# Last stage of a fused two-layer network: key steps and denominators in other slots, reciprocals spread as high and low rows, a fourth gelu buffer

### What does this kernel compute?

```python
# attention, per group of 8 channels; qkv and agg side by side, N = 4096 pixels
q, k = relu(q), relu(k)
kv  = einsum('bgnd,bgne->bgde', k, concat([v, 1]))       # keys x values, and key sums
out = einsum('bgnd,bgde->bgne', q, kv)
out = out[..., :8] / (out[..., 8:] + 1e-15)              # numerators / denominators
x   = x + batch_norm(conv1x1(out, w_proj))
# experts: t = layernorm(x), E = 8, hidden size 128
w   = top2(softmax(t @ router_w.T)), normalised
x   = x + t + sum_e w[:, e] * (gelu(t @ w1[e] + b1[e]) @ w2[e] + b2[e])
```

### What was edited?

- The products down run LAG = 4 units behind, with four buffers each of `hid` and `scaled` (`hid_scaled` grows by two chunks); `finish` moves to the slots 8k + 3, the stores and the loads of the residual by one slot. The ring of normalised tokens has 11 chunks in place of 12, and some constants are staged in `X`, to make room.
- Key steps of images 2 and on: four turns in slots 35 to 38, the other twelve in 47 to 58, products one slot behind each; relus in slots 54 to 61, `key_matrices` in slot 61. The sums move to bank 3, the turned gates to bank 7.
- DEN = 0: denominators in slots 0 and 1. On DVE both denominators now come before the second half reciprocal, and the reciprocals are split into a high part rounded to fp32r and a low part (`split_reciprocal`). `cast` spreads both with fp32r products, high and then low, for two chunks each.

```diff
-    LAG, RING, GATES = 3, 12, 5
+    LAG, RING, GATES = 4, 11, 5
...
-        hid_scaled = sb("hid_scaled", [128, 6 * CH])
+        hid_scaled = sb("hid_scaled", [128, 8 * CH])
...
-        den, rec = sb("den", [128, CH]), two("rec", [128, CH])
-        rows = den
         fix = two("fix", [128, CH])
+        den = [sb("den", [128, CH]), fix[1]]
+        rows = den[0]
+        rech1, recl1 = sb("rech1", [128, CH], F32R), sb("recl1", [128, CH], F32R)
...
-        hid, scaled = [[chunk(hid_scaled, j * 3 + k) for k in range(3)] for j in range(2)]
+        hid, scaled = [[chunk(hid_scaled, j * 4 + k) for k in range(4)] for j in range(2)]
...
+        rech, recl = [norm.high[0], rech1], [norm.parts[0], recl1]
...
-        hid_bank, moe_bank, turned = lambda n: bank(n % 2), lambda m: bank(2 if m % 2 else 4), bank(3)
+        hid_bank, moe_bank, turned = lambda n: bank(n % 2), lambda m: bank(2 if m % 2 else 4), bank(7)
         pair_bank, y_bank, stat = ps[:, 6 * CH:8 * CH], bank(5), bank(5)
         early = lambda b: b < 2
-        kv = lambda b, s: bank(4 if early(b) else 7)[:, s * 256:s * 256 + 129]
+        kv = lambda b, s: bank(4 if early(b) else 3)[:, s * 256:s * 256 + 129]
         key_bank = lambda b, u, j: bank(u % 2 * 2 + j if early(b) else 5 + j)
         side = lambda b, u: u % 2 if early(b) else 0
-        keys_from = lambda b: (0, 22)[b] if early(b) else KEYS
+        def key_at(b, i):
+
+            if early(b):
+                u = i - (0, 22)[b]
+                return u if 0 <= u < KVS else None
+            return KEY_SLOTS.index(i) if i in KEY_SLOTS else None
+
...
-        DEN, NUM, CAST, PROJECT, MEANS, CENTRE = 2, 4, 6, 9, 25, 28
-        INVERT, SCALE, LOGITS, TURN_LOGITS, EXP, KEYS, RELU = 36, 40, 43, 46, 49, 47, 58
+        DEN, NUM, CAST, PROJECT, MEANS, CENTRE = 0, 4, 6, 9, 25, 28
+        INVERT, SCALE, LOGITS, TURN_LOGITS, EXP, RELU = 36, 40, 43, 46, 49, 54
+        KEY_SLOTS, KEY_MATRICES = (35, 36, 37, 38) + tuple(range(47, 59)), 61
...
-                        if b >= 0 and i in (19, 35, 51):
-                            store(b, (i - 19) // 16)
-                        if b + 2 < B and 1 <= i - keys_from(b + 2) <= 8:
-                            load_keys(b + 2, i - keys_from(b + 2) + 7)
-                        if b + 2 < B and 9 <= i - keys_from(b + 2) <= 16:
-                            load_queries(b + 2, i - keys_from(b + 2) - 9)
+                        if b >= 0 and i in (20, 36, 52):
+                            store(b, (i - 20) // 16)
+                        turned_key = key_at(b + 2, i - 1) if b + 2 < B else None
+                        if turned_key is not None and turned_key < 8:
+                            load_keys(b + 2, turned_key + 8)
...
                         pe.wait_ge(den_done, b * 2 + 2)
+                        if b:
+                            pe.wait_ge(gates_act, b * 2)
...
                 def cast(b, p, s):
                     if p == 0:
-                        pe.wait_ge(rec_done, (b * 2 + s + 1) * 2)
+                        pe.wait_ge(rec_done, (b * 2 + s + 1) * 4)
                     if s == 0:
                         pe.wait_ge(num_done, (b * PAIRS + p) * 2 + 2)
                     else:
                         pe.wait_ge(att_done, (b * PAIRS + p) * 2 + 1)
-                    for r in range(2):
-                        c = 2 * p + r
-                        nc.tensor.matmul(bank(6 + r), sel[on(c % 4), c // 4, :], rec[s][on(c % 4), :], start=True, stop=True).then_inc(cast_pe, 1)
+                    for half in range(2):
+                        values = (rech, recl)[half][s]
+                        for r in range(2):
+                            c = 2 * p + r
+                            last = nc.tensor.matmul(bank(6 + r), sel[on(c % 4), c // 4, :], values[on(c % 4), :],
+                                                    start=(half == 0), stop=(half == 1))
+                    last.then_inc(cast_pe, 2)

                 def project(b, c):
...
                     if u == 0 and not early(b):
+                        pe.wait_ge(norm.std_act, norm.at[1] + b - 1 + 2)
+                    if KEY_SLOTS[u] == 47 and not early(b):
...
                 def keys(b, i):
-                    u = i - keys_from(b)
-                    if 0 <= u < KVS:
-                        turn(b, u)
-                    if 0 < u <= KVS:
-                        products(b, u - 1)
+                    if key_at(b, i) is not None:
+                        turn(b, key_at(b, i))
+                    if key_at(b, i - 1) is not None:
+                        products(b, key_at(b, i - 1))
...
-                    if n < 3:
+                    if n < 4:
                         act.wait_ge(kv_pe, 2 * KVS)
-                    if n >= 3:
-                        act.wait_ge(scaled_done, n - 2)
-                    nc.scalar.activation(hid[n % 3][:, :], hid_bank(n), ACT.Gelu, bias=b1[:, n % E:n % E + 1]).then_inc(hid_done, 1)
+                    if n >= 4:
+                        act.wait_ge(scaled_done, n - 3)
+                    nc.scalar.activation(hid[n % 4][:, :], hid_bank(n), ACT.Gelu, bias=b1[:, n % E:n % E + 1]).then_inc(hid_done, 1)
...
-                    if i < 2:
-                        relu(b, 6 + i)
...
                 def denominator(b, s):
                     dve.wait_ge(den_pe, b * 2 + s + 1)
-                    nc.vector.tensor_scalar(den[:, :], bank(5 + s), eps_a[:, :], None, ALU.add).then_inc(den_done, 1)
+                    nc.vector.tensor_scalar(den[s][:, :], bank(5 + s), eps_a[:, :], None, ALU.add).then_inc(den_done, 1)
                     dve.wait_ge(den_done, b * 2 + s + 1)

                 def reciprocal(b, s, h):

+                    half = slice(h * CH // 2, (h + 1) * CH // 2)
+                    nc.vector.reciprocal(den[s][:, half], den[s][:, half]).then_inc(rec_done, 1)
+                    dve.wait_ge(rec_done, (b * 2 + s) * 4 + h + 1)
+
+                def split_reciprocal(b, s):
                     if b:
                         dve.wait_ge(cast_pe, b * 4 * PAIRS)
-                    half = slice(h * CH // 2, (h + 1) * CH // 2)
-                    nc.vector.reciprocal(rec[s][:, half], den[:, half]).then_inc(rec_done, 1)
-                    dve.wait_ge(rec_done, (b * 2 + s) * 2 + h + 1)
+                    nc.vector.tensor_copy(rech[s][:, :], den[s][:, :]).then_inc(rec_done, 1)
+                    dve.wait_ge(rec_done, (b * 2 + s) * 4 + 3)
+                    nc.vector.tensor_tensor(recl[s][:, :], den[s][:, :], rech[s][:, :].bitcast(F32), ALU.subtract).then_inc(rec_done, 1)
+                    dve.wait_ge(rec_done, (b * 2 + s) * 4 + 4)

                 def weighted(b, p, s):
                     n = (b * PAIRS + p) * 2 + s
...
                     if i == DEN + 2:
+                        denominator(b, 1)
                         reciprocal(b, 0, 1)
-                        denominator(b, 1)
-                    if i == DEN + 3 or i == DEN + 4:
-                        reciprocal(b, 1, i - DEN - 3)
+                    if i == DEN + 3:
+                        split_reciprocal(b, 0)
+                        reciprocal(b, 1, 0)
+                    if i == DEN + 4:
+                        reciprocal(b, 1, 1)
+                        split_reciprocal(b, 1)
                     if pair_at(i, CAST):
...
-                        if n >= E and n % E == 2:
+                        if n >= E and n % E == 3:
...
-                        if b + 2 < B and i == UNITS - 1:
+                        if b + 2 < B and i == KEY_MATRICES:
```

More of the change, by code:

```diff
@@ L316, in scale, with tile_tables @@
                                                 op0=ALU.mult, op1=ALU.mult, accum_out=total(c)).then_inc(self.out_done, 1)
-def tile_tables(nc, ctx, tag):
+def tile_tables(nc, ctx, tag, stage=None):
     sb = lambda name, shape, dt=F32: ctx.enter_context(nc.sbuf_tensor(tag + name, shape, dt))
     ones, sign = sb("ones", [128, 48]), sb("sign", [128, 2])
-    back32, back = sb("back32", [128, 2, 128]), sb("back", [128, 2, 128], F32R)
+    back32 = sb("back32", [128, 2, 128]) if stage is None else stage
+    back = sb("back", [128, 2, 128], F32R)
     return (ones, back, sign), back32, [(ones[:, :], "tile_ones"), (sign[:, :], "tile_sign"), (back32[:, :, :], "tile_back")]
@@ L1805, in _ @@
                             load_gates(b, (i + 6) // 2)
-                        if b >= 1 and i == 3:
+                        if b >= 1 and i == 4:
                             store(b - 1, PAIRS - 1)
-                        if 0 <= b + 1 < B and i == 4:
+                        if 0 <= b + 1 < B and i == 5:
                             load_x2(b + 1)
@@ L1859, in down @@
                     pe.wait_ge(scaled_done, n + 1)
-                    nc.tensor.matmul(moe_bank(n // E), w2[:, e, :], scaled[n % 3][:, :], start=False, stop=(e == E - 1)).then_inc(moe_pe, 1)
```

(7 more changed lines are left out.)

19 lines of the change are left out of this document (11 added, 8 removed).

### What did one profiled run look like?

One profiled execution on the slowest core, in us unless ns is written; L12 is line 12 of the kernel. 1 busy time (PEld: TensorE's weight loads), 2 busy tenths in 40 slices (PEclk: granted clock), 3 DMA queues, 4 the chain that ended last, 5 costly groups with the idle time before them and its releaser, 6 DMA issues. The chain is left out here.

```text
span 3372.5 us, 65666 instructions
## 1 busy us (share of the span) xinstructions
PE 2998.9 (89%) x26308; PEld 1662.9 (49%) x26308; DVE 1694.6 (50%) x2317; ACT 1509.2 (45%) x2275; POOL 854.8 (25%) x694
## 2 busy tenths in 40 slices
PE   6796837999999867999996869999999999999989
PEld 1293214555555434656654425546464645546455
DVE  6732865777775321111112255655565646556475
ACT  4423614677776531121213434545454545545434
POOL 3603502444444311111110112121312122121222
PEclk7686758999999868999997889999999999999999
DMA  5626742144444227777766444646455564646344
GB/s 194 240 40 218 296 190 89 75 153 156 156 156 158 107 103 185 216 208 216 207 182 237 125 145 153 233 140 225 148 193 192 176 200 159 216 144 223 108 147 159
DMA packets 233869, 579.30 MB, mean 172 GB/s; under 512 B 38444, under 2 KB 105260, under 8 KB 225068
## 3 DMA queue, kind: packets, MB, share of 16 engines
q1 hardware_dynamic: 233684, 576.88, 51.4%
HBM read 383.86 MB, written 192.94 MB: 171 GB/s over the span
## 5 line engine op out<-in xcount | busy, mean ns | idle before, releaser
L2162 DVE TENSOR_TENSOR d_hid_scaled<-d_hid_scaled,d_gate 128x512 f32<-128x512 f32 x512 | 401.9, 797 | 436.1 <-PE d_ps L1860 265.6
L1860 PE MATMUL d_ps<-d_hid_scaled,d_w 128*128 128x512 f32 x1024 | 524.6, 594 | 4.5 <-DVE d_hid_scaled L2162 4.5
L1558 PE MATMUL c_ps<-c_pad,c_weight 32*32 32x512 f32 x13824 | 474.8, 602 | 28.9 <-ACT c_pad L1510 18.2
L2029 ACT ACTIVATE d_hid_scaled<-d_ps,d_b 128x512 f32<-128x512 f32 x512 | 349.3, 687 | 327.2 <-PE d_ps L1848 320.5
L1558 PEld LDWEIGHTS c_ps<-c_pad,c_weight 32*32 32x32 f32 x13824 | 287.1, 103 | 216.7 <-issue 132.0
L1846 PE MATMUL d_ps<-d_tnh,d_w1h 128*128 128x512 f32 x512 | 318.3, 622 | 19.7 <-ACT d_hid_scaled L2029 19.0
L2114 POOL CAST d_tnh<-d_TN 128x512 fp32r<-128x512 f32 x64 | 47.3, 739 | 856.5 <-PE d_ps L1848 819.3
L1189 PE MATMUL b_ps<-b_hid,b_w2s 128*128 128x512 f32 x512 | 260.4, 593 | 0.0
L1619 DVE COPY c_pad<-c_P 128x1024 f32<-128x1024 f32 x48 | 33.4, 696 | 415.7 <-PE c_ps L1558 380.8
L1510 ACT ACTIVATE c_pad<-c_P 128x1024 f32<-128x1024 f32 x48 | 51.8, 1080 | 393.4 <-PE c_ps L1558 373.6
L1860 PEld LDWEIGHTS d_ps<-d_hid_scaled,d_w 128*128 128x128 f32 x1024 | 194.2, 190 | 51.9 <-DVE d_hid_scaled L2162 5.9
(11 more groups left out here) (259 smaller groups left out, 5520.4 us busy)
## 6 DMA issues: line engine op xcount, KB each, us to landing
d_gate<-scratch_gates SPq DMA_DIRECT2D x256, 512.0 KB, 4.6
scratch_qkv<-b_qkv SPq DMA_DIRECT2D x64, 768.0 KB, 3.5
c_P<-scratch_qkv SPq DMA_DIRECT2D x192, 256.0 KB, 4.6
scratch_agg<-c_out SPq DMA_DIRECT2D x192, 256.0 KB, 4.9
d_buf<-scratch_qkv SPq DMA_DIRECT2D x96, 512.0 KB, 4.0
d_buf<-scratch_agg SPq DMA_DIRECT2D x96, 512.0 KB, 4.0
p_X<-in_x SPq DMA_DIRECT2D x8, 2048.0 KB, 7.4
scratch_s<-p_X SPq DMA_DIRECT2D x8, 2048.0 KB, 6.3
```

Source lines behind the costliest of these rows:

```text
L1558: end = nc.tensor.matmul(ps[on(i), k * QUADS + h, :].rearrange("p (b r w) -> p b r w", b=2, w=HB), weight[k][on(q), 2 * r + x, on(h)], pad ...
L1860: nc.tensor.matmul(moe_bank(n // E), w2[:, e, :], scaled[n % 3][:, :], start=False, stop=(e == E - 1)).then_inc(moe_pe, 1)
L2029: nc.scalar.activation(hid[n % 3][:, :], hid_bank(n), ACT.Gelu, bias=b1[:, n % E:n % E + 1]).then_inc(hid_done, 1)
L2162: nc.vector.tensor_tensor(scaled[n % 3][:, :], hid[n % 3][:, :], gate[k][:, n % 2 * CH:(n % 2 + 1) * CH], ALU.mult).then_inc(scaled_done, 1)
```

### What were the times without the change?

| what | us |
|---|---|
| median of 3 runs (lowest, highest) | 3374.39 (3373.03, 3383.49) |
| the profiled execution, all of it | 3374.29 |
| its span, first to last instruction | 3372.5 |
| PE busy in the span | 2998.9 (89%) |
| DVE busy | 1694.6 (50%) |
| ACT busy | 1509.2 (45%) |
| POOL busy | 854.8 (25%) |

### What happened to the run time?

The edit saved 1.0% of the run time.

The changed kernel takes 3340.4 us, the median of four runs (3337.5 to 3344.7), against 3373.7 us for the kernel before on the same chip. The ratio is 0.990 (95% interval 0.988 to 0.992). So it is faster, by 33 us, where 66 were forecast: the sign was right, the gain half of the forecast, and the time lies at the upper end of the range (3340).

A forecast was written before the change was run, and what follows sets the result against it. TensorE was taken as the bound, its waits worth what they last. Passes 0 to 5 give 48.6 us, pass 0 4.5 more, pass 6 8.9, before pass 0 4: 66 us off 3374.3, so 3308 us, range 3290 to 3340.

The forecast's parts named there:

- The cast: Spreading reciprocals on TensorE: two row groups in two fp32r rounds take 0.84 us, saving 0.42, eight times a pass.
- Rival 1: The cast's rounds do not run side by side, so a cast saves 0.03 us, not 0.42: 3331 us, chance 0.14.
- The head of a pass: Slots 0 to 8: denominators two slots earlier and two cheaper casts gain 4.4 us a pass (2.2 to 5.6).
- The fourth buffer is what lets it hold: Head of a pass: scalings queued behind reciprocals are wanted one slot later, which lets the 4.4 us gain hold.
- Slots 35 to 38: Key steps moved there fill TensorE's 2.1 us gelu wait; 1.3 stay at slot 38's turn, gain 0.8 us (-2 to 2.1).
- rival 2: Key copies behind the split cost 3.3 us at the turn of slot 38, not 1.3: 3320 us, chance 0.14.
- Slots 59 to 62: With the keys gone from these slots, ScalarE has less work than TensorE: gain 0.9 us a pass (0.3 to 0.9).
- Pass 0: First pass: most relus before the gates and denominators in slots 0 and 1 gain 4.5 us more (3 to 6).
- Pass 6: Gains 4.4 and 2.0, plus 2.5 in its route from a DVE and PE ring (fourth buffer 1.9, finish 0.6): 8.9 us.
- The gates: Head of a pass: turned gates land at T + 3.2, wanted by the first scaling at T + 4.6, cover 1.4 us.
- Rivals 3 and 4: Gates land late, 3331 us, chance 0.10; landing so long it eats the gain, 3385 us at 17 us, chance 0.04.
- Before pass 0: Filling pass without units: second denominator ahead of a half reciprocal (1.8 us), shorter casts less splits, gain 4 us (1 to 6).

The follow-up runs named there:

- u1: Changed kernel with reciprocals cast by fp32 products and no splits on VectorE, as before the change: 3340.9 us, ratio 0.9890 to the kernel before.
- c3: c2_all with reciprocals cast by fp32 products and no splits on VectorE: 3322.1 us, ratio 0.9842 to the kernel before.
- w1: Changed kernel with VectorE's weighted product ahead of finish and scalings in slots 7, 11, 15 and 19: 3329.7 us, ratio 0.9874 to the kernel before.
- w2: Changed kernel with GpSimd's split of the next chunk started five up products later, in slot 8: 3325.8 us, ratio 0.9853 to the kernel before.
- u3: Changed kernel with three gelu buffers and LAG 3, as before the change: 3336.6 us, ratio 0.9873 to the kernel before.
- w3: Changed kernel with ScalarE's two key copies of slot 37 ahead of the split of the inverse: 3326.4 us, ratio 0.9855 to the kernel before.
- a0_after: The changed kernel run again, unedited, as base line of its variants: 3341.1 us, ratio 0.9898 to the kernel before.
- w5: Changed kernel with VectorE's first denominator and half reciprocal ahead of the two scalings in slot 1: 3330.5 us, ratio 0.9858 to the kernel before.
- w6: Changed kernel with GpSimd's split of the next image's first chunk in slot 60, not 55: 3336.7 us, ratio 0.9879 to the kernel before.
- c2_all: Changed kernel with five changes of order on VectorE, GpSimd and ScalarE together: 3294.3 us, ratio 0.9753 to the kernel before.

### Why was the prediction right or wrong?

**The cast: right.** 0.86 us against 0.84 forecast, two rounds side by side. Rival 1 falls (it needed over 1.1). u1 and c3 put the saving at 0.40 a cast (forecast 0.42). That slots 9 to 19 gave the 2.0 us to the tenth is luck in part: the six casts gave 2.4, the wait for the last weighted product of pair 1 (0.47 us, forecast 0.5) cost 0.6 with what follows it, as w1 shows, and 0.2 is a bias product that LAG = 4 moved from slot 19 to slot 20, where the table has it as a loss.

**The head of a pass: the term that failed.** 4.4 us were forecast and 1.3 came, on average over passes 1 to 5. It has three faults.
- The working ended with the second cast's wait. The chain was worked out to T + 21.2; the cast came at T + 22.35 (2714.08; PE stood there at T + 20.6 and not T + 20), since the chain began at T + 6.5 and not T + 5.9, and the two scalings ahead of the weighted product took 1.71 us and not 1.28. Behind it the sum went on at PE's pace, without a second look at DVE: the second weighted product, 2.38 us of scalings behind the first, was late by another 0.86. Together 2.1 us of pass 4 (25.7 and not 23.6).
- The 0.62 us of a scaling were read where POOL is idle. The prediction left out what POOL does in slots 7 and 8 (2711.63 to 2715.68 above). w2 priced that at 1.4 to 2.2 us a pass, rows at 1.2 GHz among it.
- The 1.4 us behind the old wait, at 1.2 GHz, were read in pass 4 and taken for all passes. Pass 3 of the kernel before doesn't have them:
```profile
2544.16 1.09 PE L1896 MATMUL d_ps<-d_buf,d_num_w 32*32 32x512 f32 x16 [2.29 <-DVE d_den L2182]
2545.99 1.02 PE L1860 MATMUL d_ps<-d_hid_scaled,d_w 128*128 128x512 f32 x2
```
  The same wait, and the next down product is 1.83 us on, not 3.21. Only passes 1, 4 and 6 had paid, so the others could win little or nothing of it (2 and 3 have 27.9 and 27.5 us in slots 0 to 8 before the change, pass 4 has 29.1); and the new waits brought such rows back in passes 2, 3 and 6.

**"The fourth buffer is what lets it hold": wrong.** u3 runs as fast with three: its down product of slot 7 waits 0.74 us for a scaling, but PE stands for the weighted product right behind it anyway.

**Slots 35 to 38: the mechanism was right, a size was off.** The turn of slot 38 waits 1.65 us behind the split, as the step said (1.1 to 1.3 forecast; rival 2's 3.3 falls), so 0.4 of 0.8 us came. w3 shows that the rest was to be had by ACT's order alone. **Slots 59 to 62:** 1.1 (forecast 0.9).

**Pass 0: wrong.** The numerators are early, as forecast, but then the second cast waits 5.4 us. The forecast followed the denominators on PE and not DVE. DVE's first scaling stands ahead of them and waits for the first gate's load until 1966.8, so in a0_after DVE takes up the first denominators at 1968.0, 3.3 us after PE is through with them (1964.7). w5 shows it, with 3.8 us.

**Pass 6: wrong.** The earlier trace rows was read as a ring of DVE and PE. It was POOL (w6): the pair still takes 3.33 us. The fourth buffer did take 2.9 us of PE's time out of slots 47 to 58, but they only moved: DVE sets the turned gates, and 7.9 us of wait stand there in place of the earlier trace rows's 3.3. With three buffers, u3 takes the same 37.8 us for slots 47 to 62 as a0_after. Of the 5.6 us that pass 6 missed, 2.7 are the head's, 1.2 the route's, and 1.5 are the rows at 1.2 GHz in slots 40 and 41, which the kernel before doesn't have.

**The gates: right.** They are landed before the first scaling in passes 1 to 6; DVE never waits for them there. Rivals 3 and 4 fall.

**Before pass 0: the number is not the change's.** 7.2 us came and 4 were forecast. The wait for the second denominator did fall by the 1.8 us forecast (3.52 to 1.71), but the first denominators came 1.5 us later into the stage (25.9 us and not 24.4), and the second cast waits 2.2 us more for its weighted product (1.47 to 3.66), which the sum left out. The rest is how fast the same stretch ran: at a granted clock of 0.71 before and 0.83 after, and u1 and c3 show that the clock alone is worth 8.5 us there. No gain ahead of pass 0 is shown. **Pass 7** has one down product more, 0.9 us, which the sum didn't count.

**The range.** Its upper end was built from rivals 1 and 3 with part of rival 2, and none of them happened. That the time lies at this end is luck: what took the gain is the head of the pass, pass 0 and pass 6.

What isn't settled: why the clock falls in some passes and not in others behind the same wait, and why it differs ahead of pass 0.

### What carries over to other kernels?

When a chain is moved earlier, work it out on its engine to the last product that anybody waits for, not to the first, and ask of each instruction that stands in it when it is wanted: five such changes of order were worth 47 us here, 45.5 of them in the seven passes, where the change itself has 30. A saving on the engine that sets the time, paid for on the engine that feeds it, is worth nothing until the feeding chain has room. Read a price in several passes, and beside what the other engines do there, before it is multiplied by their number.

### What did the hardware show that I had not expected?

Two scalings of 128x512 from SBUF took 1.28 us alone, 1.71 and 2.38 us beside POOL's subtraction and addition, and 3.33 us beside them in the route; POOL's own subtraction took 1.28 us alone and 3.21 us there, beside DVE's 2048 wide product and those scalings (a0_after, pass 6):
```profile
3209.41 2.58 DVE L2258 TENSOR_TENSOR d_ATT<-d_ATT,d_before 128x2048 f32<-128x2048 f32 x1
3209.93 3.21 POOL L2132 TENSOR_TENSOR d_tnl<-d_TN,d_tnh 128x512 fp32r<-128x512 f32 x1
```
The weighted product, with an input in PSUM, stayed at 1.21 us, and a half reciprocal at 1.75 with 0.85 us of POOL beside it.

A wait of 1.7 us of PE was followed by rows at 1.2 GHz in some passes and not in others, and not in the same ones in two executions of the same kernel (0.7 us each). With the waits gone, as in c2_all, slots 7 and 8 are the same to 0.01 us in six passes.
